# Score products of a fused attention and feed-forward block in two row tiles of 64, with new instruction orders on five engines

**Trace summary.** How to read it: one execution, slowest core, us unless ns; L and a number is a source line. 1 busy time by engine, 2 the same in 40 slices (tenths; PEclk the granted TensorE clock), 3 DMA queues, 4 the chain that set the end, 5 groups by cost and what they waited for, 6 DMA issues and landing times.

```text
span 908.9 us, 16991 instructions
## 1 busy us (share of the span) xinstructions
PE 774.3 (85%) x5714; PEld 375.4 (41%) x5714; DVE 631.5 (69%) x1134; ACT 536.7 (59%) x833; POOL 622.0 (68%) x627
## 2 busy tenths in 40 slices
PE   5856789898989897998989896989989898988646
PEld 4423344353535343443535352544435353534121
DVE  2236668686868787687878686786878686878422
ACT  2345356757584857567574847566675757565513
POOL 7026486869586977669695868768696969686820
PEclk9979979899989999899999898998999899999978
DMA  8524474786769594876778685768668585645621
GB/s 323 145 48 81 92 125 86 128 176 115 169 119 187 105 186 84 154 168 128 151 118 172 135 182 78 167 131 155 148 129 175 106 174 106 104 117 93 142 49 76
DMA packets 329175, 121.03 MB, mean 133 GB/s; under 512 B 316783, under 2 KB 317447, under 8 KB 329083
## 3 DMA queue, kind: packets, MB, share of 16 engines
q1 hardware_dynamic: 328507, 119.22, 64.6%
q10 hardware_dynamic: 576, 0.64, 0.2%
HBM read 22.77 MB, written 16.78 MB: 44 GB/s over the span
## 4 chain that ended last, share of the span: by engine, by line
PE 71%; DVE 6%; issue 6%; DMA 5%; ACT 5%; POOL 4%; SPq 1%; ACTq 0%; POOLq 0%; DVEq 0%
PE tr_banks L1606 18%; PE mm_banks L1606 18%; PE lg_banks L1643 9%; PE mm_banks L1707 7%; PE mm_banks L1661 7%; PE lg_banks L1640 3%; PE tr_banks L1698 3%; PE mm_banks L1717 3%; ACT inner L977 2%; DMA xT<-x_parts 2%; DMA pT<-p_parts 2%; PE mm_banks L1598 2%; DMA probs<-in_mask_1x1xSxS_ik 1%; POOL p_parts L732 1%; DVE stats L1323 1%
## 5 line engine op out<-in xcount | busy, mean ns | idle before, releaser
L732 POOL TENSOR_TENSOR p_parts<-probs,p_parts 128x616 f16<-128x616 f32 x128 | 171.9, 1356 | 44.6 <-ACT p_parts L957 44.4
L1606 PE MATMUL tr_banks<-xT,wqT 128*128 128x512 f16 x768 | 181.1, 388 | 10.4 <-DMA xT<-x_parts 8.3
L1606 PE MATMUL mm_banks<-woT,aT 128*128 128x512 f16 x768 | 170.9, 379 | 7.2 <-issue 4.7
L726 POOL TENSOR_TENSOR probs<-probs,row_inv 128x616 f32<-128x616 f32 x128 | 153.9, 1217 | 5.0
L1643 PE MATMUL lg_banks<-k_blocks,qT 128*128 128x308 f16 x768 | 145.2, 304 | 0.0
L1287 DVE TENSOR_REDUCE row_max<-lg_banks 128x8 f32<-128x616 f32 x128 | 101.2, 791 | 47.1 <-PE lg_banks L1643 46.3
L957 ACT ACTIVATE p_parts<-probs 128x616 f16<-128x616 f32 x128 | 90.4, 709 | 50.2 <-POOL probs L726 44.1
L1606 PEld LDWEIGHTS tr_banks<-xT,wqT 128*128 128x128 f16 x768 | 74.0, 99 | 110.4 <-issue 32.3
L1291 DVE TENSOR_TENSOR probs<-lg_banks,row_max 128x616 f32<-128x616 f32 x128 | 102.4, 800 | 20.9 <-POOL p_parts L732 7.4
L949 ACT ACTIVATE probs<-probs 128x616 f32<-128x616 f32 x128 | 90.6, 711 | 43.6 <-DVE probs L1291 43.4
L1301 DVE TENSOR_REDUCE row_sum<-probs 128x8 f32<-128x616 f32 x128 | 96.5, 786 | 27.6 <-ACT probs L949 22.5
(11 more groups left out here) (92 smaller groups left out, 997.8 us busy)
## 6 DMA issues: line engine op xcount, KB each, us to landing
xr<-in_x SPq DMA_DIRECT2D x32, 512.0 KB, 5.2
out_x<-xr SPq DMA_DIRECT2D x32, 512.0 KB, 3.2
v_now<-v_blocks SPq DMA_DIRECT2D x6, 384.0 KB, 2.9
pT<-p_parts SPq DMA_TRANSPOSE x128, 3.6
k_blocks<-kT_all SPq DMA_DIRECT2D x32, 38.5 KB, 3.9
pT<-in_L_xattn_Wk SPq DMA_DIRECT2D x1, 1024.0 KB, 9.1
wq_raw<-in_L_xattn_Wq SPq DMA_DIRECT2D x1, 1024.0 KB, 13.2
qT<-in_L_xattn_Wv SPq DMA_DIRECT2D x1, 1024.0 KB, 15.1
```

Source lines behind the costliest of these rows:

```text
L726: pool.tensor_tensor(block_of(k), block_of(k), inv, ALU.mult).then_inc(probs_ready, 1)
L732: pool.tensor_tensor(p_parts[:, k % PS, 1, 0:2 * LW], probs[:, k % 4, :], p_parts[:, k % PS, 0, 0:2 * LW], ALU.subtract).then_inc(p_lowere ...
L1606: last = pe.matmul(bank, stationary(a, c), moving(b, c), start=(n == 0), stop=(n == len(passes) - 1))
```

**Timings so far.**

| | before |
|---|---|
| time, median of 3 runs | 910.9 us (909.92 to 912.0) |
| the profiled execution: its time, its span | 910.64 us, 908.9 us |
| TensorE matmuls (PE) busy | 774.3 us, 85% of the span |
| VectorE (DVE), ScalarE (ACT), GpSimd (POOL) busy | 631.5, 536.7 and 622.0 us |
| mean granted TensorE clock, as a share of full speed | 0.929 |
| PE's share of the chain that ended last | 71% |

**Task.**

```python
def layernorm(x): return (x - x.mean(-1)) / sqrt(x.var(-1) + 1e-5)

q, k, v = layernorm(x) @ Wq.T, ctx @ Wk.T, ctx @ Wv.T      # 16 heads of 32
logits = einsum("bhqd,bhkd->bhqk", q, k) / sqrt(32)
logits = where(mask == 0, -1e9, logits)
a = einsum("bhqk,bhkd->bhqd", softmax(logits), v)
x = x + a @ Wo.T

s = layernorm(x) @ Win + bin_                              # 512 -> 64
h = relu(s[..., None] * W1 + b1)                           # 64 -> 64 x 16
g = einsum("btmh,mh->btm", h, W2) + b2                     # 64 x 16 -> 64
x = x + g @ Wout + bout                                    # 64 -> 512
```

**Change tried.** A half's two banks still get one mask product each over 308 columns. The three score products of a bank (128 contraction rows, 308 columns) become six of 64 contraction rows and 154 columns: contraction rows 0 to 63 write bank 0, rows 64 to 127 write bank 1, and the two alternate. `k_blocks` then holds two heads of 77 keys per 64 rows instead of four per 128 rows, so its zero blocks are half as wide. Which head stands at which place of a half changes (`HEAD_AT`), and with it the cuts of v and the order of the cuts in `pv`. A change of keys is 8 DMAs instead of 4, with the same bytes.

Apart from that, no operation is added or removed, but its place in the order of its engine changes: in the fill steps, the loop step and the drain steps of TensorE, VectorE, ScalarE and GpSimd, and in the DMA issues of SyncE. In the fill, the weights for v and for the output projection come behind most of the first q products. In the diff, TensorE's loop step stands for the five engines; the other reordered calls are left out.

```diff
--- before.py
+++ after.py
@@ -75,8 +75,8 @@
 TR_SETUP = [("ctxT", c) for c in range(C)] + [("inner", 0), ("inner", 1)] + [(w, c) for w in ("wkT", "wqT") for c in range(C)]
 TR_ORDER = {
     FILL: (
-        (LATE, "wvT", 0), (LATE, "wvT", 1), (LATE, "wvT", 2), (LATE, "wvT", 3), (LATE, "woT", 0), (LATE, "woT", 1),
-        (LATE, "woT", 2), (LATE, "woT", 3), (FRONT, "q", 0), (FRONT, "q", 1), (FRONT, "q", 2), (FRONT, "q", 3),
+        (FRONT, "q", 0), (FRONT, "q", 1), (FRONT, "q", 2), (LATE, "wvT", 0), (LATE, "wvT", 1), (LATE, "wvT", 2),
+        (LATE, "wvT", 3), (FRONT, "q", 3), (LATE, "woT", 0), (LATE, "woT", 1), (LATE, "woT", 2), (LATE, "woT", 3),
     ),
     LOOP: (
         (FFN, "pre", 4), (FFN, "pre", 5), (FFN, "pre", 6), (FFN, "pre", 7), (FRONT, "q", 0), (FRONT, "q", 1),
@@ -100,8 +100,8 @@
     ),
     DRAIN: (
         (FFN, "g", 0), (BACK, "pv", 2), (BACK, "pv", 3), (FFN, "out", 0), (BACK, "wo", 2), (BACK, "wo", 3),
-        (SOFT, "pv", 0), (SOFT, "pv", 1), (SOFT, "wo", 0), (SOFT, "wo", 1), (FFN, "out", 1), (BACK, "s", 0),
-        (FFN, "out", 2), (FFN, "out", 3),
+        (SOFT, "pv", 0), (SOFT, "pv", 1), (SOFT, "wo", 0), (SOFT, "wo", 1), (FFN, "out", 1), (FFN, "out", 2),
+        (BACK, "s", 0), (FFN, "out", 3),
     ),
 }
 
@@ -152,19 +152,22 @@
     return group, k % HALVES, HALVES * step.i + k
 
 
+HEAD_AT = [HC * (place // 2 % 2) + 2 * (place // HC) + (place + place // 2) % 2 for place in range(2 * HC)]
+
+
 def cuts():
 
 
     for n in range(PB):
-        for h in range(2 * HC):
-            first, last = max(KEYS * h, P * n), min(KEYS * (h + 1), P * (n + 1))
+        for place in range(2 * HC):
+            first, last = max(KEYS * place, P * n), min(KEYS * (place + 1), P * (n + 1))
             if first < last:
-                yield n, h, first - KEYS * h, first - P * n, last - first
+                yield n, HEAD_AT[place], first - KEYS * place, first - P * n, last - first
 
 
 CUTS = list(cuts())
-HEAD_CUTS = [c for n, c in enumerate(CUTS) if c[1] not in [d[1] for d in CUTS[:n]]]
-TAIL_CUTS = [c for c in CUTS if c not in HEAD_CUTS]
+HEAD_CUTS = sorted((c for n, c in enumerate(CUTS) if c[1] not in [d[1] for d in CUTS[:n]]), key=lambda c: c[1])
+TAIL_CUTS = sorted((c for c in CUTS if c not in HEAD_CUTS), key=lambda c: c[1])
 
 
 def tile_group(step, t):
@@ -247,7 +250,7 @@
         win = sb("win", [P, 2, C, M], F16)
         kT_all = sb("kT_all", [P, B, 2, C, KEYS], F16)
 
-        k_blocks = sb("k_blocks", [P, 2, 2, C, LW], F16)
+        k_blocks = sb("k_blocks", [P, 2, 2, C, 2 * KEYS], F16)
         v_blocks = sb("v_blocks", [P, B - 1, len(CUTS), 4 * DK], F16)
         v_now = sb("v_now", [P, 2, len(CUTS), 4 * DK], F16)
         wq_raw = sb("wq_raw", [P, C, D], F32)
@@ -435,10 +438,11 @@
 
                 for j in range(HC):
                     rows = slice(DK * j, DK * (j + 1))
-                    sp.dma_start(
-                        k_blocks[rows, buffer, :, :, KEYS * j:KEYS * (j + 1)].rearrange("p a c k -> p (a c) k"),
-                        kT_all[rows, bass.ds(batch, 1), :, :, :].rearrange("p b a c k -> p (b a c) k"))\
-                        .then_inc(k_ready[buffer], 16)
+                    for odd in range(2):
+                        place = (j + odd) % 2
+                        sp.dma_start(
+                            k_blocks[rows, buffer, :, odd:C:2, KEYS * place:KEYS * (place + 1)],
+                            kT_all[rows, batch, :, odd:C:2, :]).then_inc(k_ready[buffer], 16)
 
             sp.wait_ge(pool_const, 4)
             for c in (C - 2, C - 1):
...
@@ -1627,7 +1650,7 @@
                         tr.wait_read(pe, step.before(), "q", c)
                 buffer = step.v % 4 // 2
                 if k == 0 and step.v % 2 == 0:
-                    pe.wait_ge(k_ready[buffer], 16 * HC * (step.t + step.v // 4 + 1))
+                    pe.wait_ge(k_ready[buffer], 16 * 2 * HC * (step.t + step.v // 4 + 1))
                 if not (isinstance(n, int) and n < 2):
                     pe.wait_ge(shifted, n - 1)
                 elif step.first(0) and k == 0:
@@ -1635,13 +1658,16 @@
                     pe.wait_ge(pool_const, 11)
                 rows = slice(P * t, P * (t + 1))
                 for b in range(2):
-                    c = 2 * u + b
-                    bank = lg_banks[:, k % 2, b, 0:LW]
-                    pe.matmul(bank.rearrange("p (h k) -> p h k", k=KEYS), ident16[:, :],
+                    pe.matmul(lg_banks[:, k % 2, b, 0:LW].rearrange("p (h k) -> p h k", k=KEYS), ident16[:, :],
                               mask_bias[:, g.slot, t, :].unsqueeze(1).broadcast_to([P, HC, KEYS]), start=True, stop=False)
-                    for m, (qp, kp) in enumerate(((0, 0), (0, 1), (1, 0))):
-                        last = pe.matmul(bank, qT[:, g.parity, qp, c, rows], k_blocks[:, buffer, kp, c, :],
-                                         start=False, stop=(m == 2))
+                for m, (qp, kp) in enumerate(((0, 0), (0, 1), (1, 0))):
+                    for n in range(2):
+                        c = 2 * u + n
+                        for b in range(2):
+                            dims = slice(M * b, M * (b + 1))
+                            last = pe.matmul(lg_banks[:, k % 2, b, 2 * KEYS * n:2 * KEYS * (n + 1)],
+                                             qT[dims, g.parity, qp, c, rows], k_blocks[dims, buffer, kp, c, :],
+                                             start=False, stop=(m == 2 and n == 1))
                 last.then_inc(lg_ready, 1)
 
             def pv(step, pair, b):
@@ -1730,40 +1756,42 @@
                 front, soft, late = (FRONT in step.parts, SOFT in step.parts, LATE in step.parts)
                 if soft:
                     logits(step, 0)
...
+                    late_wo(step)
+                if soft:
                     wo(step, 1)
-                    logits(step, 7)
 
             def loop_step(step):
                 front, soft, back, ffn = (FRONT in step.parts, SOFT in step.parts, BACK in step.parts, FFN in step.parts)
+                if soft:
+                    logits(step, 0)
                 if ffn:
                     ffn_g(step, 0)
                     ffn_pre(step, 4)
                     ffn_pre(step, 5)
                 if soft:
-                    logits(step, 0)
                     logits(step, 1)
                 if ffn:
                     ffn_pre(step, 6)
@@ -1780,16 +1808,15 @@
                     ffn_out(step, 2)
                 if soft:
                     logits(step, 3)
+                if ffn:
+                    ffn_out(step, 3)
                 if front:
                     q(step, 1)
-                if ffn:
-                    ffn_out(step, 3)
-                if soft:
-                    logits(step, 4)
                 if back:
                     pv(step, 1, 0)
                     pv(step, 1, 1)
                 if soft:
+                    logits(step, 4)
                     logits(step, 5)
                 if back:
                     wo(step, 2)
@@ -1797,36 +1824,37 @@
                 if front:
                     q(step, 2)
                 if soft:
+                    logits(step, 6)
                     pv(step, 0, 0)
                     pv(step, 0, 1)
                 if front:
                     q(step, 3)
                 if soft:
-                    logits(step, 6)
                     wo(step, 0)
                     wo(step, 1)
                 if back:
                     ffn_in(step)
-                if soft:
-                    logits(step, 7)
-                if back:
                     ffn_pre(step, 0)
                     ffn_pre(step, 1)
+                if soft:
+                    logits(step, 7)
+                if back:
                     ffn_pre(step, 2)
                     ffn_pre(step, 3)
 
             def drain_step(step):
                 front, soft, back, ffn = (FRONT in step.parts, SOFT in step.parts, BACK in step.parts, FFN in step.parts)
-                if soft:
-                    logits(step, 0)
                 if ffn:
                     ffn_g(step, 0)
                     ffn_pre(step, 4)
+                if soft:
+                    logits(step, 0)
+                if ffn:
                     ffn_pre(step, 5)
+                    ffn_pre(step, 6)
                 if soft:
                     logits(step, 1)
                 if ffn:
-                    ffn_pre(step, 6)
                     ffn_pre(step, 7)
                 if front:
                     q(step, 0)
...
```

More of the change, by code:

```diff
@@ L565, in fill_step @@
                     turn_h(step, 1)
+                if late:
+                    place_values(step)
             def loop_step(step):
@@ L609, in drain_step @@
                     turn_p(step, -3)
+                if ffn:
+                    reload(step, 1)
+                if back:
                     turn_p(step, -2)
+                if ffn:
+                    next_keys(step)
+                if back:
```

(147 more changed lines are left out.)

192 lines of the change are left out of this document (67 added, 125 removed).

**Effect.** The kernel now needs 2.4% less time.

The changed kernel takes 889.1 us in the median (888.14 to 890.3, four runs), against 910.6 us of the kernel before on the same chip: a ratio of 0.976, with a 95% interval of 0.975 to 0.978. The profiled execution spans 887.4 us (before: 908.9).

The account below looks back on a forecast made before the run. The prediction took TensorE to bound the loop steps: 910.9 us, less 26 us from the score products in row tiles, less a guessed 3 us from the new orders in fill and drain, gave 882 us, range 862 to 907.

Parts of the forecast that it names:

- TensorE bounds the loop steps: Loop steps: TensorE is the limit, busy 92.69 us in 100, against 78.23 for VectorE and 77.57 for GpSimd.
- A half of scores saves 0.34 us: Six score products of a half on TensorE: 0.44 us in row tiles instead of 0.78, saving 0.34 us.
- The ratio of 0.56: Feed-forward input: a column tile's 0.124 us against 0.222 for a whole product, taken as how well two row tiles overlap.
- 60% of it reaches the end: Whole kernel: of the 44 us TensorE does less over 128 halves, 60%, 26 us, shortens the kernel.
- 44 us of which 26 arrive: Score products over 128 halves: TensorE does 44 us less, and 26 us of that shortens the kernel.
- The orders of the loop only decide how much passes, and fill and drain give 3 us: New instruction orders: in the loop they only set how much saving passes; in fill and drain a guessed 3 us more.
- strongest way to a slower kernel: Score products: row tiles do not overlap, a half takes 0.94 us, 12 us reach the end, 923 us; slower had chance 0.17.

**Why the time came where it was forecast, by terms that were not the forecast's.**

**The main cause.** Of the 21.5 us, the new instruction orders account for more than the row tiles. With the orders alone and the old products the kernel took 896.1 us (895.6 to 898.2), 13.9 less than before; with the row tiles alone and the old orders 900.9 us (897.4 to 906.7), 9.1 less. The two ratios, 0.986 and 0.990, multiply to the 0.976 of the whole change. In the 12 steps of the loop, which together became 23.3 us shorter, the orders alone took off 14.9 us and the row tiles alone 4.8.

**TensorE bounds the loop steps: partly right.** It was busy 546.6 of 599.6 us in 12 loop steps, more than any other engine. But an engine busy for 91% of a stretch is not one whose work is the step's length: with 19.3 us of its busy time gone in those steps, and nothing else changed in the orders, they became 4.8 us shorter. Its idle time grew by 14.5 us, in waits that were there already: for the feed-forward part on VectorE and ScalarE, for the transposed probabilities, and ahead of the output projection. TensorE's share of the chain that ended last, 71% before, was 59% with the row tiles alone, 52% with the orders alone and 51% in the changed kernel.

**A half of scores saves 0.34 us: too large.** A half of scores is one tile of 128 rows against 8 heads: two mask products and six score products. The forecast scaled the six by 0.56, the ratio of a product in the column tiles of the feed-forward input to a whole one. The half became 0.18 us shorter at full clock, 0.88 instead of 1.06. Row tiles overlap, as assumed: the two products of a pair start 3 to 4 ns apart, and the pairs follow each other every 0.07 us, where a whole product took 0.13, so six pairs take 0.41 us instead of 0.78. That alone would save 0.37 us. What the step left out is the change between whole products and tiles, 0.09 to 0.10 us each way, twice in a half: 0.37 - 0.19 = 0.18. The ratio of 0.56 was no measure of it: it divides 1.49 us by 12, and these run from the first start of the column tiles to the modelled end of the last. The change into tiles lies before them, and the last pair counts with its whole 0.38 us, while running pairs start 0.216 us apart. By starts, the next product comes 1.42 us after the first tile at 455.37:

```profile
456.79 0.31 PE L1640 MATMUL lg_banks<-mask_bias,ident 128*128 128x308 bf16 x1
```

Over 128 halves the saving is 128 x 0.18 = 23 us instead of 44. The test: with the mask products of two neighbouring halves put together, which takes away two changes and no work, the two halves took 1.56 us instead of 1.77, in all 12 steps alike.

The Trainium skill, in "TensorEngine Tiling (Array Packing)", Key Properties, says that changing the tiling mode drains the engine and that tiles load weights and multiply in parallel. The trace agrees as far as it goes: a change costs 0.09 to 0.10 us, though no row shows the drain itself, and in a pair the weight loads, like the products, start 3 to 4 ns apart.

**60% of it reaches the end: too large for the row tiles.** Of TensorE's 23 us, 9.1 reached the end with the old orders, 40%, and only part of that in the loop: the 12 loop steps, with 96 of the 128 halves, gave 4.8 us in the traced execution, the drain 1.8, and 3.9 us came from the fill, which ends where the first products of the feed-forward input start. That end moves by itself, though: two executions with the same fill, one of the kernel before and one with TensorE's loop order alone changed, had it at 155.6 and 157.5 us. With the new orders the row tiles are worth 896.1 - 889.1 = 7 us, and 8.4 us in the 12 loop steps (584.7 to 576.3). So the step "44 us of which 26 arrive" should have been "23 us of which 7 to 9 arrive".

**The orders of the loop only decide how much passes, and fill and drain give 3 us: wrong.** The orders have a gain of their own, and it lies in the loop: with them and the old products, 12 loop steps took 584.7 us instead of 599.6. In the traced executions TensorE's idle time falls by 4.6 us: it waits less for ScalarE (12.4 to 2.2 us) and more for VectorE (28.0 to 35.5). Its busy time falls by 10.3 us, and there the clock differs: before, the lower level of 1.2 GHz, the half clock, is granted for 71.7 of the 599.6 us, with 59.1 us of products in them, and with the new orders and old products for 37.5 us, with 35.0 us of products. Products of 512 columns start 0.427 us apart there and 0.216 at full clock, so I estimate the price of the clock at half of the products' time, 29.5 and 17.5 us.

That the clock makes most of the gain is not shown, however. Over the span the granted clock was 0.924 to 0.934 in ten executions of the kernel before and 0.935 to 0.945 in four with the new orders and the old products; the traced one of these had the 0.945 and took 896.0 us, and one at 0.937 took 895.6. With TensorE's new loop order as the only change the clock was as high, 0.937 to 0.947, and the kernel took 905.1 us. There the 12 loop steps took 594.3 us, with 9.1 us less busy and 3.8 us more idle time than before; with the new loop orders of the other engines added, the idle time fell by 8.4 us and the steps to 584.7 us. So TensorE's order alone already raised the clock, and gained 4.8 us; the rest of the loop's gain came with the other engines' orders, and mostly as shorter waits.

With the row tiles on top of the new orders, the half clock is back at 58.0 us (53.4 of products, an estimated price of 26.7), and TensorE's busy time falls by 12.6 us only, against 19.3 with the old orders.

Fill and drain gave nothing. In the whole change the fill ended 0.5 us earlier, which is less than it moves by itself, and the drain's three steps took 133.3 us instead of 131.0. With the old orders of the drain three of the kernels traced have 129.2 to 131.0 us there, with the new ones four have 133.3 to 134.6, so the new orders of the drain lose some 4 us.

**The orders work as a set.** With TensorE's new loop order alone the kernel took 905.1 us; with every order but TensorE's loop order changed, and the row tiles in, 919.6, 1% slower than before. In that one the output projection waited 20.9 us in 12 steps for VectorE, a wait that is absent from the loop steps of the kernel before and of the changed one. Its 12 steps are 30.3 us longer than those of the changed kernel, 16.6 us by idle and 13.7 by busy time; the half clock, with 67.8 us of products instead of 53.4, makes an estimated 7 of the 13.7, and the rest is open.

**The sum.** The forecast had 26 us from the row tiles and 3 from the orders of fill and drain; measured alone they are 9 from the row tiles, and 14 from the orders, all of them from the loop (14.9 there; a fill 3.5 us shorter and a drain 3.6 us longer cancel). The total was close because two errors went against each other, which is luck. The forecast's strongest way to a slower kernel, row tiles that do not overlap, did not happen.

What stays open: why the half clock is granted less often with the new orders and the old products. In the changed kernel the half-clock stretches of the loop mostly begin some 4 to 5 us after the feed-forward input's products, around the end of an idle stretch of 3.0 us of TensorE; but in the kernel with the new orders and the old products some steps have an idle stretch of 2.99 us at the same place and no half clock at all, and the first two steps of the changed kernel's loop have none after 2.83 and 2.92 us. How the stretch of work before it matters was not tested, and each kernel has been traced in one execution only.

**What to carry to other kernels.**

Before splitting a product into row or column tiles, read the distance of starts at a place in the trace where the engine already goes from whole products to tiles and back, and charge it twice for every stretch of tiles: here 0.19 us a half, against 0.37 gained. Put stretches of tiles next to each other, or next to another stretch in the same mode, so that one change serves several. And when PE is busy for 91% of a step with named waits in the rest, expect that shortening its products may mostly lengthen those waits, as it did here by 14.5 of 19.3 us; look for the order that fills them, which here needed the new orders of TensorE and of the other engines together.

**What the hardware showed that was not expected.**

- The changes of TensorE's tile shape that were measured cost about the same at full clock: 0.093 us more from whole products to column tiles of 64 (0.309 instead of 0.216 us between starts) or of 32 (0.224 instead of 0.130), 0.10 from a whole product to row tiles (0.228 to 0.230 instead of 0.130), and 0.09 back (0.159 instead of 0.07).
- A stretch of row tiles that is followed by the column tiles of the product with v pays one change (0.157 us instead of 0.07) where the old half of whole products paid one as well (0.224 instead of 0.130). So the split adds only one change there, and such a half became 0.27 us shorter (1.15 to 0.87) instead of 0.18.
- Row tiles of 64 rows give nearly a factor of two while they run: a pair of 154-column products, which stands for one whole product of 308 columns, every 0.069 us (median) instead of 0.130.
